# Worklist table read as plain words, maxima rows turned inside SBUF, expert weights requested before the token rows

**Profiler page.** The page is one execution under the profiler, slowest core; times in us unless marked ns, Lnnn a source line. Parts: engine busy times, 40 slices in busy tenths (PEclk is TensorE's granted clock), DMA queues, the critical chain, the costliest instruction groups (busy, mean ns, idle before and its releaser), DMA issues.

```text
span 833.4 us, 25212 instructions
## 1 busy us (share of the span) xinstructions
PE 594.3 (71%) x7467; PEld 434.7 (52%) x7468; DVE 461.7 (55%) x1380; ACT 248.9 (30%) x619; POOL 308.7 (37%) x397
## 2 busy tenths in 40 slices
PE   2378676777647888999977594975976950788870
PEld 1166565666532333333356393773865940777760
DVE  5456566778576444312157858848659561333434
ACT  2444452222102433444411323313313220332320
POOL 5245545665644433444400030430332334333340
PEclk9688888999768999999999696966957955999995
DMA  3188775544623777322200000000000004687765
GB/s 100 20 246 231 205 200 130 105 101 109 138 63 101 206 202 209 78 62 58 60 3 1 0 5 1 4 28 0 4 28 2 10 27 123 198 271 230 255 206 155
DMA packets 78366, 86.96 MB, mean 104 GB/s; under 512 B 11449, under 2 KB 57081, under 8 KB 78297
## 3 DMA queue, kind: packets, MB, share of 16 engines
q1 hardware_dynamic: 56652, 55.92, 23.9%
q10 hardware_dynamic: 16908, 20.37, 7.6%
q0 software_dynamic: 4736, 9.79, 6.4%
HBM read 70.14 MB, written 15.90 MB: 103 GB/s over the span
## 4 chain that ended last, share of the span: by engine, by line
PE 45%; DMA 16%; DVE 16%; issue 10%; SPq 5%; POOLq 3%; POOL 2%; ACT 1%; DVEq 1%; ACTq 0%
PE bank L658 8%; PE bank L768 6%; DMA mk<-in_mask 6%; DMA w_s<-in_W 6%; PE bank L669 5%; PE bank L652 4%; PE bank L804 4%; PE bank L627 4%; PE bank L868 2%; POOLq L272 2%; PE bank L614 2%; DVE mx L1144 1%; PE bank L746 1%; PE bank L879 1%; POOL routed L548 1%
## 5 line engine op out<-in xcount | busy, mean ns | idle before, releaser
L512 POOL TENSOR_TENSOR q<-qT,head 128x512 f32<-128x512 f32 x138 | 146.0, 1060 | 129.4 <-PE bank L658 103.7
L971 ACT ACTIVATE pT<-bank 128x1024 f32<-128x1024 f32 x69 | 70.7, 1024 | 106.1 <-PE bank L658 106.1
L1144 DVE TENSOR_REDUCE mx<-bank 128x8 f32<-128x1024 f32 x69 | 84.2, 1221 | 19.4 <-PE bank L627 19.0
L627 PE MATMUL bank<-kv,q 64*128 64x128 f32 x1104 | 93.1, 316 | 0.0
L1200 DVE TENSOR_TENSOR state<-state,bank 128x256 f32 x69 | 29.1, 421 | 108.2 <-PE bank L669 106.6
L627 PEld LDWEIGHTS bank<-kv,q 64*128 64x128 f32 x1104 | 78.8, 216 | 10.0 <-issue 2.5
L614 PE MATMUL bank<-cw,wk 128*128 128x128 f32 x138 | 39.4, 373 | 61.7 <-DVE kv L1140 42.2
L658 PE MATMUL bank<-q,kb 64*128 64x512 f32 x276 | 79.8, 655 | 1.6 <-DMA kb<-kvd 0.8
L516 POOL DMA_DIRECT2D mk<-in_mask x69 | 39.8, 577 | 80.6 <-DVE kv L1140 50.7
L556 POOL TENSOR_TENSOR a1T<-eye,mdT 128x256 f32<-128x256 f32 x16 | 13.0, 814 | 151.4 <-DVE mdl L1357 151.4
L573 POOL DMA_INDIRECT pairs<-ys,dest x39 | 37.4, 959 | 76.6 <-DVE ys L1468 72.4
(11 more groups left out here) (318 smaller groups left out, 1138.7 us busy)
## 6 DMA issues: line engine op xcount, KB each, us to landing
hkB<-in_ctxT SPq DMA_DIRECT2D x32, 384.0 KB, 3.2
hkA<-in_ctxT SPq DMA_DIRECT2D x32, 352.5 KB, 4.3
w_s<-in_W ACTq DMA_DIRECT2D x39, 256.0 KB, 3.8
w_s<-in_W SPq DMA_DIRECT2D x39, 256.0 KB, 3.5
kvd<-kv ACTq DMA_DIRECT2D x69, 132.0 KB, 2.6
vb<-kvd SPq DMA_DIRECT2D x69, 68.0 KB, 1.9
cw<-in_ctxT SPq DMA_DIRECT2D x69, 64.0 KB, 2.3
mk<-in_mask POOLq DMA_DIRECT2D x69, 64.0 KB, 3.7
```

Of the source, the lines that this page charges most:

```text
L512: return pool.tensor_tensor(q8[s][:], qT[:, bass.ds(b * S, S)].unsqueeze(1).to_broadcast([P, PAIRS, S]), head8[:].unsqueeze(2).to_broadcas ...
L627: mm = pe.matmul(EB[s][:, half, p * P:p * P + P], q8[s][r, 2 * p:2 * p + 2, :], kv[s][r, 0:KW], start=True, stop=True)
L971: act.activation(pT[s][:].rearrange("k p n -> k (p n)"), EB[s].rearrange("k h n -> k (h n)"), ACT.Exp).then_inc(s_exp, 1)
L1144: dve.tensor_reduce(mx[s][:], EB[s].rearrange("p h (j k) -> p (h j) k", k=KW), AX.X, ALU.max, negate=True).then_inc(s_nb, 1)
```

**Starting point.**

| what | before |
|---|---|
| median of three runs | 833.22 us |
| profiled execution, its own time | 834.92 us |
| its span | 833.4 us |
| mean granted TensorE clock | 0.849 of full speed |
| TensorE matmul busy | 594.3 us (71%) |
| VectorE busy | 461.7 us (55%) |
| GpSimd busy | 308.7 us (37%) |
| ScalarE busy | 248.9 us (30%) |
| pass A, first to last maxima reduction | about 54 to 238 us |
| of its 69 windows, reduced by 138 us | 28 |
| pass B | about 247 to 418 us |
| expert tiles | about 702 to 812 us |

**Reference program.**

```python
def xattn(values, keys, query, mask):            # B=32, Sq=64, Sk=1601, 16 heads of 8
    v, k, q = split(values @ Wv.T), split(keys @ Wk.T), split(query @ Wq.T)
    energy = einsum('bhqd,bhkd->bhqk', q, k)
    energy = where(mask == 0, 1e-20, energy)
    out = einsum('bhqk,bhkd->bhqd', softmax(energy / sqrt(8), axis=3), v)
    return merge(out) @ Wo.T + bo

def ffn(x):                                      # 2048 tokens, D=128, F=512, E=8, top 2
    weights, sel = top_k(x @ Wg, 2)
    h = relu(einsum('td,edf->etf', x, W1) + b1)
    out_e = einsum('etf,efd->etd', h, W2) + b2
    return sum over the two picked experts of softmax(weights) * out_e

x = x + xattn(ctx, ctx, layernorm(x), mask)
x = x + memory(layernorm(x))                     # 4 heads of 32, chunks of 64 tokens
x = x + ffn(layernorm(x))
```

**Patch.**

1. The table holds four rows of plain words (slot, batch, window, start), one word for each item. A trip's three words are read by one register load into three registers, with no arithmetic after it.
2. `mall` is laid out as [P, 4*B, KW], and each of its six rows is written by one transfer from `mt`, inside SBUF: three on ScalarE's queue, three on SyncE's. `mrd` is gone. TensorE waits once for all six, instead of for batches 0 to 3 and then for the rest, and reads four separate runs of 128 columns.
3. SyncE asks for the first four W1 tiles before it waits for the routed rows.
4. The eight blank stores go from GpSimd's queue, behind the last scatter, to ScalarE's queue, ahead of the exponential of the gate and of the W2 tiles, with a semaphore of their own.

```diff
-        def slots_of(eng, t, row=0):
-            word = eng.value_load(table[0:1, row, bass.ds(t, 1)], min_val=0, max_val=2 ** (R * SLOTBITS) - 1)
-            return [keep(eng, (word >> (SLOTBITS * k)) & (2 ** SLOTBITS - 1), B) for k in range(R)]
-        def batches_of(eng, t):
-            return [keep(eng, b - (b >> 5), B - 1) for k, b in enumerate(slots_of(eng, t))]
...
-        def starts_of(eng, t):
-            return [keep(eng, SK - KW - KW * c + (KW * WINDOWS - SK) * ((c + 4) >> 4), SK - KW)
-                    for k, c in enumerate(windows_of(eng, t))]
+        def fetch(eng, row, first, regs):
+            eng.reg_load(regs, table[0:1, row, bass.ds(first, R)])
+
+        def words(eng, row, first, top):
+            regs = fresh_registers(eng)
+            fetch(eng, row, first, regs)
+            return [held(reg, top) for reg in regs]
...
-            sp.wait_ge(s_mrd, 48)
             sp.wait_ge(s_init, R + 2)
-            for part, (lo, hi) in enumerate(((0, 4), (4, B))):
-                sp.dma_start(mall[0:6, lo:hi, :], mrd[lo:hi].rearrange("b h t j n -> (h t) b (j n)")).then_inc(s_mr[part], 16)
+            for t in range(3):
+                sp.wait_ge(s_split, t + 1)
+                turned_row(sp, t, 1)     # dma mall[3*half+t] <- mt[:, t, half, :]
...
             sp.wait_ge(s_tiles, 2)
-            sp.wait_ge(s_routed, 16 * (2 * TILES + E))
-            sp.wait_ge(g["tile_done"], 1)
...
+            for j in range(NW):
+                weights(j)
+            sp.wait_ge(s_routed, 16 * 2 * TILES)
+            sp.wait_ge(s_ends, 16 * E)
+            sp.wait_ge(g["tile_done"], 1)
             for j in range(NT + 2):
                 if j < NT:
                     rows(j)
-                if j >= 2:
+                if j >= NW + 2:
                     weights(j - 2)
...
-                bs, ks = batches_of(pool, it + 1), starts_of(pool, it + 1)
+                bs, ks = words(pool, BATCH_, R * it + R, B - 1), words(pool, START_, R * it + R, SK - KW)
...
-            for e in range(E):
-                r = pool.value_load(end_t[0:1, e:e + 1], min_val=0, max_val=E * SLOTS - P)
-                pool.dma_start(routed[bass.ds(r, P), :], blank[:]).then_inc(s_routed, 16)
...
                     if s == R - 1:
-                        carry_on(pe, batch_regs, batches_of(pe, it + 1))
+                        fetch(pe, BATCH_, R * it + R, batch_regs)
...
             for t in range(3):
                 act.wait_ge(s_split, t + 1)
-                act.dma_start(mrd[:, :, t, :, :].rearrange("b h j n -> j b h n"), mt[:, t, :, :]).then_inc(s_mrd, 16)
+                turned_row(act, t, 0)
...
             act.wait_ge(g["total_psum"], 1)
+            act.wait_ge(s_tiles, 1)
+            act.wait_ge(s_fill, 16)
+            for e in range(E):
+                r = act.value_load(end_t[0:1, e:e + 1], min_val=0, max_val=E * SLOTS - P)
+                act.dma_start(routed[bass.ds(r, P), :], blank[:]).then_inc(s_ends, 16)
             act.activation(pw[:, 1, :], ldiff[:], ACT.Exp).then_inc(s_lexp, 1)
```

More of the change, by code:

```diff
@@ L47 @@
 ITEMS = B * WINDOWS + 4
-TRIPS = ITEMS // R
-SLOTBITS, WINBITS = 6, 4
 VC = 17
@@ L112, in build @@
         kvd = nc.dram_tensor("kvd", (ITEMS, P, KVC), F32, kind="Internal").ap()
-        mrd = nc.dram_tensor("mrd", (B, 2, 3, 4, KW), BF16, kind="Internal").ap()
         pairs = nc.dram_tensor("pairs", (2 * TOK + 6, D), F32, kind="Internal").ap()
@@ L140, in build @@
         pw = sb("pw", [P, 2, TILES])
-        table = sb("table", [1, 3, TRIPS], I32)
-        slotf = sb("slotf", [1, ITEMS])
-        packf = sb("packf", [1, 3, TRIPS])
+        table = sb("table", [1, 4, ITEMS], I32)
         npairs = sb("npairs", [1, 2], I32)
@@ L164, in build @@
                 xn0T = sb("xnrmT", [P, TOK], stack=st0)
-            mall = sb("mall", [P, B, 4 * KW], BF16, stack=st1)
+            mall = sb("mall", [P, 4 * B, KW], BF16, stack=st1)
             qT = sb("qT", [P, TOK], stack=st1)
@@ L231, in build @@
             "window_in", "wmask_in", "skipped_keys_in", "kv_stored", "kb_in", "vb_in"))
-        s_mr = [sem(f"mrow_in{s}") for s in range(2)]
+        s_mr = sem("max_rows_in")
         s_pool, s_wlv, s_wlp, s_var0, s_sd0, s_xn0, s_xn0T, s_xn0Ts, s_qp, s_qT, s_dcy, s_mskd, s_init = (sem(n) for n in (
@@ L237, in build @@
         s_tab = sem("table_ready")
+        s_ends = sem("ends_blanked")
         s_q8, s_k, s_v, s_E, s_kTm, s_vsb, s_nb, s_sumA = (sem(n) for n in (
             "qblocks", "k_psum", "v_psum", "energy_psum", "k_ready", "v_ready", "negmax", "headA_sum"))
-        s_nm, s_nmT, s_split, s_mrd, s_emx = (sem(n) for n in (
-            "max_all", "maxT_psum", "max_split", "max_rows_stored", "skip_exp"))
+        s_nm, s_nmT, s_split, s_emx = (sem(n) for n in ("max_all", "maxT_psum", "max_split", "skip_exp"))
         s_q8b, s_EB, s_exp, s_pv, s_add, s_sumB = (sem(n) for n in (
@@ L273, in keep, with fresh_registers @@
             return bass.RuntimeValue.of_register_unchecked(reg, min_val=0, max_val=top)
[L275 to L280, removed]
+        def fresh_registers(eng):
+            return [eng.alloc_register(f"word{next(fresh)}") for k in range(R)]
         def held(reg, top):
             return bass.RuntimeValue.of_register_unchecked(reg, min_val=0, max_val=top)
-        def slots_of(eng, t, row=0):
-            word = eng.value_load(table[0:1, row, bass.ds(t, 1)], min_val=0, max_val=2 ** (R * SLOTBITS) - 1)
-            return [keep(eng, (word >> (SLOTBITS * k)) & (2 ** SLOTBITS - 1), B) for k in range(R)]
-        def batches_of(eng, t):
-            return [keep(eng, b - (b >> 5), B - 1) for k, b in enumerate(slots_of(eng, t))]
-        def windows_of(eng, t):
-            word = eng.value_load(table[0:1, 1, bass.ds(t, 1)], min_val=0, max_val=2 ** (R * WINBITS) - 1)
-            return [keep(eng, (word >> (WINBITS * k)) & (2 ** WINBITS - 1), WINDOWS - 1) for k in range(R)]
-        def starts_of(eng, t):
-            return [keep(eng, SK - KW - KW * c + (KW * WINDOWS - SK) * ((c + 4) >> 4), SK - KW)
-                    for k, c in enumerate(windows_of(eng, t))]
+        def fetch(eng, row, first, regs):
[4 more added lines that the diff above has]
+            return [held(reg, top) for reg in regs]
+        SLOT_, BATCH_, WINDOW_, START_ = range(4)
         class Chain:
@@ L324, in build, with turned_row @@
         KB, VB = bank[6], bank[7]
+        def turned_row(eng, t, half):
+            eng.dma_start(mall[3 * half + t:3 * half + t + 1, :, :], mt[:, t, half, :]).then_inc(s_mr, 16)
         @block.sync
@@ L342, in windows @@
                 return [ctxT[bass.ds(b, 1), :, bass.ds(k0, KW)].rearrange("a p n -> p (a n)")
-                        for b, k0 in zip(batches_of(sp, t), starts_of(sp, t))]
+                        for b, k0 in zip(words(sp, BATCH_, R * t, B - 1), words(sp, START_, R * t, SK - KW))]
             def headA(i):
@@ L517, in mask_in @@
                     .then_inc(s_mk[s], 16)
-            firsts = batches_of(pool, 0)
-            for s, k0 in enumerate(starts_of(pool, 0)):
+            firsts = words(pool, BATCH_, 0, B - 1)
+            for s, k0 in enumerate(words(pool, START_, 0, SK - KW)):
                 mask_in(firsts[s], k0, s)
@@ L535, in _ @@
             with pool.Fori(0, n - 1) as it:
-                bs = batches_of(pool, it + 1)
+                bs = words(pool, BATCH_, R * it + R, B - 1)
                 for s in range(R):
@@ L565, in _ @@
             scatter(GROUPS - 1)
-            pool.wait_ge(s_tiles, 1)
-            pool.wait_ge(s_fill, 16)
-            for e in range(E):
-                r = pool.value_load(end_t[0:1, e:e + 1], min_val=0, max_val=E * SLOTS - P)
-                pool.dma_start(routed[bass.ds(r, P), :], blank[:]).then_inc(s_routed, 16)
             for j in range(NT):
@@ L651, in energyT @@
                 for half in range(2):
-                    pe.matmul(EB[s][:, half, :], onesb[:, half, :], mall[:, bass.ds(b, 1), :].rearrange("p a n -> p (a n)"),
+                    pe.matmul(EB[s][:, half, :], onesb[:, half, :], mall[:].rearrange("p (j b) n -> p j b n", b=B)[:, :, bass.ds(b, 1), :].rearrange("p j a n -> p j (a n)"),
                               start=True, stop=False)
@@ L671, in weighted @@
                 mm.then_inc(s_pv, 1)
-            batch_regs = carried(pe, "batch_next")
-            carry_on(pe, batch_regs, batches_of(pe, 0))
+            batch_regs = fresh_registers(pe)
+            fetch(pe, BATCH_, 0, batch_regs)
             def trip_b(it, first=False):
@@ L684, in _ @@
             pe.wait_ge(s_init, R + 2)
-            pe.wait_ge(s_mr[0], 16)
+            pe.wait_ge(s_mr, 96)
             pe.wait_ge(s_nb, R * n)
@@ L688, in _ @@
             trip_b(0, True)
-            pe.wait_ge(s_mr[1], 16)
-            pe.matmul(bank[7][0:1, 0:1], ones[0:1, 0:1], ones[0:1, 0:1], start=True, stop=True)
             with pe.Fori(1, n) as it:
@@ L925, in _ @@
```

(21 more changed lines are left out.)

**Predicted.** Pass A was taken as bound by register work once a trip, no engine's arithmetic; pass B by TensorE. Savings of 11 + 6 + 6 + 1 + 7.5 = 31.5 us gave 802 us, range 786 to 818.

**Outcome.** The edit saved 4.3% of the run time.

| | before | after |
|---|---|---|
| median, four runs each | 831.36 us | 797.96 us |
| range | 829.25 to 838.59 | 791.05 to 799.84 |
| ratio after/before, 95% interval | | 0.9568 [0.9484, 0.9652] |
| profiled execution, its own time | 834.92 us | 798.49 us |
| its span | 833.4 us | 796.9 us |

What follows compares the result with a forecast made beforehand.

Steps and rivals of the forecast that it cites:

- Pass A, forecast 17 us: Pass A: register work once a trip ends the waits; plain words save 11 us in the late half, 6 in the early.
- the stretch with heavy transfers: Early half of pass A, 9 us a trip: SyncE decodes too, but transfers, busy 0.78, allow only 6 us.
- the late stretch: Late half of pass A: trips of 7.2 us fall to some 6.4, so 13 trips give 11 us.
- GpSimd's way from its product to the next mask request: Pass A: 4.4 us for a 1.1 us product and decoding; with plain words the decoding shrinks to perhaps 0.6 us.
- VectorE loses 1.47 us at its own decoding: Pass A: VectorE's gap of 1.47 us is its decoding and shrinks to perhaps 0.6 us with plain words.
- Pass B, forecast 6 us: Pass B: TensorE bounds it and idles 15 of its first 99 us, mostly decoding at trip starts; half counted, 6 us.
- In the second half the queue already runs ahead, nothing there: Second half of pass B: TensorE's queue is already ahead, so plain words save nothing.
- The maxima rows, forecast nothing: Before pass B's first addition: new row transfers save nothing, since the addition waits for VectorE's clearing of state and residual.
- the decoding ahead of it: Before pass B's first addition: only the decoding ahead of VectorE's clearing goes, 1 us.
- The way to the other side that I had named: Slow three-word reads in each queue, and six rows taking over 15 us, hold pass B up: 843 us; slower, chance 0.03.
- The tail, forecast 7.5 us: Tail: blank stores leave GpSimd's queue, four W1 requests move ahead; first product 7.5 us earlier, tiles keep their rate.
- ScalarE's eight stores fit beside the last scatters: Tail: the blank stores moved to ScalarE fit beside the last scatters, while GpSimd's queue ends 4.3 us earlier.

**Why the prediction was right, and where a step of it failed.**

The main cause: register work that three engines (GpSimd, SyncE and TensorE) did once a trip, in front of a request or a product that others waited for, is gone. With plain words alone the kernel took 805.6 us beside 832.8 (ratio 0.9652 [0.9475, 0.9830]), with all four parts 797.96 beside 831.36 (0.9568 [0.9484, 0.9652]). I forecast 802 us and a gain of 31.5; between the medians it was 33.4. That it comes so close is partly luck: pass A and B gained more than I had said, the tail less, and one step was wrong.

**Pass A, forecast 17 us, measured 21.5.** The mechanism was right: GpSimd and SyncE took apart packed words ahead of the mask and window requests. With GpSimd's decoding put back alone pass A took 183.7 us in place of 170.3, with SyncE's in pass A and TensorE's in pass B 179.7 (one run each). The terms were mis-sized. I gave the stretch with heavy transfers 6 us because transfers were busy 0.78 there; the first 27 windows saved 11.2. SyncE's decoding cost most there, 7.7 us when put back. The transfers had room: over those windows they moved 218 GB/s before, busy 0.81 of the time, and 253 GB/s after, busy 0.92. For the late stretch, the windows from the 28th on, I had 11 us, and it saved 10.3, but by luck, out of two errors that cancel: I had counted 41 windows in the last 99 us of pass A where there were 37, so a trip took about 8.0 us and not 7.2; and I let it fall to 6.4, where it stopped at 7.4 in most trips, 7.6 in the mean. GpSimd's way from its product to the next mask request, which I let shrink from 4.4 us to the product and 0.6 us, took 2.9 us. I had no term for the clock: TensorE's matmuls of pass A were busy 126.9 us in place of 141.4 at a granted clock of 0.96 in place of 0.86. How much of the 21.5 us came by that, and how much by the shorter waits themselves, no run separates.

**The step that failed: "VectorE loses 1.47 us at its own decoding".** The gap is still there with nothing to decode, 1.42 us in the same place, and a loop that holds two trips did not remove it (0.9589, beside 0.9568). It is the minimum `mst<-mst,mx`, which takes 1.67 us and not 0.17 when it starts together with a GpSimd product: it then ends only when the product and the mask request behind it are over. The gap that I had read as decoding in the kernel before was such a minimum too, of 1.72 us. With the maxima in PSUM, the minimum having one SBUF input, all 69 took 0.17 us, pass A 157.7 us and the kernel 781.8 us, and the late trips came down to 6.1 to 6.6 us, about the 6.4 that I had forecast. The Trainium skill, page "SBUF — State Buffer", section "Who interferes with whom", says that a VectorE instruction with two SBUF inputs contends with a GpSimd instruction that reads SBUF. This case's trace agrees: 1.67 us with both inputs in SBUF, 0.17 us with one in PSUM, beside the same GpSimd products. And the wait ate part of the gain: these minima took 29.7 us in all before and 41.3 after, of which 69 x 0.17 = 11.7 us is their own work. Before, 16 of the 69 minima were long, from 0.65 to 1.87 us; after, 21 were, and 19 of them took 1.63 to 1.75 us. With GpSimd no longer late the trips fell into step, most of them 7.4 us long, and in nearly each one a minimum met a product at its start. In the windows from the 28th on there were hardly more long ones, 13 and not 12, but they waited longer, 18.5 us beyond their own work in place of 13.3; in the first 27 windows there were 8 in place of 4, and 10.9 us in place of 4.3.

**Pass B, forecast 6 us, measured 10.2.** TensorE's own decoding was the cause, as forecast: put back, pass B took 162.1 us in place of 152.7, against 162.9 before. I had counted half of the idle time in the first half, and 7.9 us were saved there. "In the second half the queue already runs ahead, nothing there" was wrong: those trips fell from 6.73 to 6.53 us, 2.3 us in all. In the chain of waits this hardly showed, as two gaps of 0.03 and 0.04 us a trip.

**The maxima rows, forecast nothing.** Right. The first matmul that reads them starts 3.9 us after VectorE begins to clear `state` in the kernel before (at 247.8) and 3.8 us in the kernel after (at 225.7). The first addition comes only 14.6 and 13.1 us after the same moment, in both when VectorE is through with what stands ahead of it. For the decoding ahead of it I had 1 us. With the rows still going through DRAM, pass B took 153.1 us, as good as 152.7. The way to the other side that I had named did not come: the six rows landed 4.0 to 5.3 us after their requests, not over 15.

**The tail, forecast 7.5 us, measured about 5.** With the two parts of the tail alone the kernel took 828.5 us beside 832.8 (0.9934 [0.9882, 0.9985]), 1 to 10 us saved. The step that failed is that ScalarE's eight stores fit beside the last scatters. Their requests end 0.4 us behind the last scatter, as they take 1.1 us each, 8.4 us in all, and the last one landed 4.3 us after its request, with four W1 tiles of 256 KB under way, where it had taken 2.63 us before. So the first row request came 15.3 us after the count of tokens in place of 17.2: 1.9 us earlier, not the 4.3 that GpSimd's queue was freed of. From there to the first product it took 3.8 us in place of 6.2. So the first product with W1 came 19.1 us after the count of tokens, and not 15.8. In the profile after the tiles then took 102.8 us in place of 97.7, so that from the count to the end it saved nothing (149.1 us, 148.9 before), but with the same tail in five other kernels (the two parts alone, GpSimd's decoding put back, SyncE's and TensorE's put back, the loop of two trips, the maxima in PSUM) they took 102.4, 98.4, 96.2, 101.1 and 95.6 us: this varies with the same code in the tail, and what sets it stays open.

**At the start** 1.4 us were saved that I had not counted. The first trip's requests also wait for their words, and the table is built in fewer steps; no run separates the two.

What stays open: the memory block, which the change does not touch, was 3.1 us shorter in the profile after (260.0 us). In the profiles of the six experiments it took from 260.4 to 265.8 us, so I do not count it as the change's.

**What to carry to other kernels.**

Look for register work in the queues, not in the busy time: GpSimd was busy 37% of the span, and the others still waited for it while it computed addresses for some 3 us between its last product and its next request. When a gap of "issue" sits behind a tiny instruction, read that instruction's duration in the timeline, and what GpSimd does in that moment, before you put the gap down to decoding, a branch or a wait. And when one engine gets out of the way, ask with whom the others now fall into step: here that took back about 12 us of VectorE's time in pass A.

**What the runs showed of the hardware that I had not expected.**

- A VectorE minimum of 128x8 with both inputs in SBUF took 1.67 us, up to 2.6 us in other runs, in place of 0.17 us, when it started together with a GpSimd product with SBUF inputs. It waited for the mask request behind the product as well (over at 152.64 us, the minimum at 152.77). A mask request by itself did not hold it up: of 18 minima that started during one in the kernel before, 16 took 0.17 us. With one input in PSUM the minimum never took more than 0.172 us.
- Three table words in one read took GpSimd's queue 0.74 and 0.93 us, so plain words are not free; they still saved 1.5 us of 4.4 on the way from product to mask request.
- TensorE's granted clock over pass A was 0.86 before, 0.96 after and 0.87 with GpSimd's decoding put back. The 16 energy matmuls of a window took 2.01 us at the lower of the two clock levels and 1.12 at the upper one; 12 windows of the kernel before were wholly at the lower level, two of the kernel after. In the kernel before each of the 12 had an idle stretch of TensorE of 1.7 to 4.2 us shortly before it. Not every stretch of that length was followed by the lower level.
